# Softmax division moved from the probabilities to a pair's output, and both heads' transposes put back to back

## The chip, the cores and the metric

One core of a Trainium2 chip runs the whole kernel. The metric is the device time of one execution in microseconds (us), on the slowest core, which here is the only one.

## What is computed

The reference is a two-layer transformer block with modulated layer norms. Layer 0 is retention attention and a routed mixture of experts, layer 1 is causal softmax attention with 16 heads of 64 over 4 batches of 1024 rows and a feed-forward part on values quantised to 4 bits. The change is in layer 1's attention alone:

```
q = jnp.einsum('qdh,bcd->bhcq', Q, x) * sq
k = jnp.einsum('qdh,bcd->bhcq', K, x) * sq
v = jnp.einsum('vdh,bcd->bhcv', V, x) * sv
att = jnp.einsum('bhcq,bhCq->bhcC', q, k) / d_query
att = jnp.where(causal, att, -jnp.inf)
p = jax.nn.softmax(att, axis=-1)
y = jnp.einsum('bhcC,bhCv->bhcv', p, v)
z = jnp.einsum('dvh,bhcv->bcd', W, y) * (math.sqrt(d_embed / d_value) / num_heads)
```

A softmax row can be divided by its sum before the product with v or after it: y is linear in p.

## The kernel before, in words

The stages follow each other: layer 0 fills the first 815 us or so, layer 1's attention runs from there to about 2067 us, and the quantised feed-forward part is the rest. The kernel is written engine by engine, and semaphores (`a["max"]`, `a["exp"]` and so on) tie the queues together; each engine runs its own list in the order written. Attention takes a batch at a time (`attention_batch`), and in a batch the 16 heads in eight pairs (`pairs_of_batch`): a first pair, a loop of three times two pairs, a last pair. A pair has eight steps, one for each tile of 128 queries; step s works on the s + 1 key tiles that the causal mask leaves.

In a pair, PE does at step s the scores of both heads (`scores_of`, L1246) into PSUM banks 0 and 1 (head 0) and 2 and 3 (head 1); transposes of the probabilities of tile s - 1 (`turn_probs`, L1278) into bank 4 for head 0 and bank 5 for head 1, at most four key tiles at a time; and the values of tile s - 2 (`values_of`, L1264), which gather in banks 6 and 7. DVE takes the masked maximum out of the score banks into SBUF (L1606), ACT makes the exponentials in place and sums them (L888), and DVE takes the reciprocal of each sum (L1618) and scales the row by it (L1621). The transposes wait for that. DVE copies head 0's transposed tiles out of bank 4 (L496), ACT copies head 1's out of bank 5 (L498). From the sixth step on the values stand between the two halves of the transposes.

The next pair's projections are done inside a pair, one at a time through bank 6: q and k in two halves each at steps 6 and 7 (`project_next`, L1215), and v's two halves in the pair that uses them, at its steps 0 and 1 (L1218). ACT and DVE take turns to copy them out (L515, L517). `take_y` (L876, ACT) copies the finished values to `yT`. When the eight pairs are through, PE forms the output product over all of them (L1346), tile by tile: for each of the eight query tiles it sums the eight pairs, so the first half (bank 0) is done when the product is half through, and DVE's `update_group` (L465 to L477) adds it to the residual and takes the norm statistics while PE does the second half. SP loads each pair's weights (`load_pair`), and POOL's part in this stage is small: inverse deviations (L301, L304) and, after the first batch, the rows for the feed-forward part (L747).

The order between engines that matters here, for the probabilities of one head:

```
scores (PE) -> masked max (DVE) -> exponential, sum (ACT)
   -> reciprocal, scaling (DVE) -> transposes (PE) -> copy (DVE or ACT) -> values (PE)
```

Of the kernel before, what the change touches and what calls it, by code (L numbers as in the profile page):

```python
# [17 lines left out]
ds = bass.ds  # L18
# [53 lines left out]
def block_model_kernel(nc, io, out):  # L72
    ctx = ExitStack()
    with ctx:
# [114 lines left out]
        denom = carve3(2 * TB)  # L189
        inv_den = carve3(2 * TB)  # L190
        mask_row = carve3(T)
# [54 lines left out]
        wT_dram = nc.dram_tensor("wT_dram", (2 * B, P, GW), F32).ap()  # L246
        delta_g = sb("delta_g", [P, GT, D])
# [17 lines left out]
        a = sems("a_", "xn xnT hT w0 w1 wz proj q_sb k_sb v_sb s max exp inv norm pT even odd pv y z delta x bn mv")  # L265
# [216 lines left out]
        PIECES_BEFORE = [sum(2 * (1 + k // GT) for k in range(i)) for i in range(TB + 1)]  # L482
        PIECES = PIECES_BEFORE[TB]

        def take_turned(eng, n, i, hh, prev, half=None):

            done = a[("even", "odd")[hh]]
            for half in range(1 + i // GT) if half is None else (half,):
                w = min(GW, (i + 1) * P - half * GW)
                eng.wait_ge(a["pT"], ONE + PIECES * n + PIECES_BEFORE[i] + 2 * half + hh + 1)  # L490
                if half == 0:

                    eng.wait_ge(a["pv"], ONE + TB * n + i - 1 + (i == 0 and not prev))
                to = probsT[:, 2 * (i % 2) + hh, half * GW:half * GW + w]
                if hh == 0:
                    eng.tensor_copy(to, bank(4)[:, 0:w]).then_inc(done, 1)  # L496
                else:
                    eng.activation(to, bank(5)[:, 0:w], ACT.Copy).then_inc(done, 1)  # L498
# [5 lines left out]
        AHEAD = ((TB - 2, 0), (TB - 2, 1), (TB - 1, 0), (TB - 1, 1))  # L504
        OWN = {0: 4, 1: 5}
# [35 lines left out]
        def _(sp):  # L541
# [83 lines left out]
            sp.dma_start(w_raw[:, 6 * P:6 * P + FI], io["w_down"]).then_inc(f["w"], 16)  # L625
            with sp.Fori(0, B) as b:
                with sp.Fori(0, AP // 2 - 1) as i:
                    for parity in range(2):
                        sp.wait_ge(a["proj"], ONE + len(PROJECTIONS) * (AP * b + 2 * i + parity + 1))
                        load_pair(2 * i + parity + 2, parity)  # L630
                for parity in range(2):
                    sp.wait_ge(a["proj"], ONE + len(PROJECTIONS) * (AP * b + AP - 2 + parity + 1))
                    load_pair(parity, parity)
# [23 lines left out]
        def _(pool):  # L657
# [69 lines left out]
            with pool.Fori(0, B) as b:  # L727
                rstd_of_batch(pool, 3, b)
# [3 lines left out]
                for g in range(NG):  # L732
# [5 lines left out]
                    for step, (to, in0, in1, op) in enumerate((  # L738
# [8 lines left out]
                        pool.tensor_tensor(to, in0, in1, op).then_inc(f["xn"] if step < 3 else f["rows"], 1)  # L747


        @block.scalar  # L750
        def _(act):
# [118 lines left out]
            def attention_batch(b, first, next_b):  # L870
# [8 lines left out]
                def pair(n, p, parity, prev, next_turn):  # L879
                    for step in range(TB):  # L880

                        between = step > GT
                        for hh in range(2):
                            u = 2 * step + hh
                            w = (step + 1) * P
                            act.wait_ge(a["max"], ONE + 2 * TB * n + u + 1)
                            row = probs[:, 2 * (step % 2) + hh, 0:w]
                            act.activation(row, row, ACT.Exp, bias=neg_max[:, u:u + 1], scale=-1.0,  # L888
                                           accum_out=denom[:, u:u + 1]).then_inc(a["exp"], 1)
                            if hh == 0:  # L890
                                if next_turn is not None and (step, 0) in AHEAD:
                                    take_projection(act, n + 1, 1 - parity, AHEAD.index((step, 0)), 6)
                                if between:
                                    take_turned(act, n, step - 1, 1, prev, 0)
                        if step:
                            take_turned(act, n, step - 1, 1, prev, 1 if between else None)
                        elif prev:
                            take_turned(act, n - 1, TB - 1, 1, True)
                            take_projection(act, n, parity, OWN[0], 6)
                        if prev and step == 1:  # L900
                            take_y(n - 1, p - 1, 1)
                        if step == GT + 1:
                            take_y(n, p, 0)
                    if next_turn is None:
                        take_turned(act, n, TB - 1, 1, True)
                        if next_b is not None:
                            modulate(next_b)
                        take_y(n, p, 1)
                        if next_b is not None:
                            first_pair(next_b)  # L910

# [61 lines left out]
        def _(pe):  # L973
# [233 lines left out]
            def attention_batch(b, first, next_b):  # L1207
# [14 lines left out]
                def project_next(n, turn, parity, m):  # L1222

                    if m == 0:
                        pe.wait_ge(a["y"], ONE + 2 * (n - 1) + 1)
                    else:
                        name, g = PROJECTIONS[m - 1]
                        pe.wait_ge(a[name + "_sb"], ONE + 2 * n + g + 1)
                    project(n, turn, parity, m, 6)

                def scores_of(n, parity, i, prev):
# [7 lines left out]
                    for hh in range(2):  # L1239
                        head = slice(hh * AD, (hh + 1) * AD)  # L1240

                        if i or prev:
                            pe.wait_ge(a["max"], ONE + 2 * TB * n + 2 * (i - 1) + hh + 1)
                        for at in range(0, (i + 1) * P, GW):
# [5 lines left out]
                def values_of(n, parity, i, part=None):  # L1250


# [544 lines left out]
```

## Time and profile before

| | us |
|---|---|
| median of 3 runs | 2274.14 (2274.0 to 2281.21) |
| profiled execution | 2276.97 |
| its span from first to last instruction | 2275.2 |

| engine | busy us | share of the span |
|---|---|---|
| PE, matmuls | 1869.4 | 82% |
| DVE | 1561.1 | 69% |
| ACT | 1049.4 | 46% |
| POOL | 234.5 | 10% |

The span's mean granted TensorE clock is 0.914 of full speed; in most of layer 1's attention it is full. Busy shares are means over stages with different limits, so they say which engine to look at and not what a change is worth. In rows of a timeline the first number is the start and the second the duration, both in us, and the bracket gives the idle time ahead of the instruction with the engine, buffer and line that ended it. PE's durations overlap, since matmuls are pipelined: how long a group holds PE is read from its start to the start of the next. `banks` is PSUM, `arena` is SBUF.

### The profile page before, as it was taken

What the parts mean: (1) busy time and instruction counts of PE and PEld (TensorE: products, weight loads), DVE (VectorE), ACT (ScalarE), POOL (GpSimd) and SP (SyncE); (2) the same over time, 40 slices, a digit from 0 to 9 for tenths busy, and PEclk for the clock granted to TensorE, in tenths of its full rate; (3) what the DMA queues carried; (4) which work ended last, traced back from release to release, by engine and by line L of the source; (5) the groups of instructions that cost most, each with busy time, mean ns of one, the idle gap of its engine ahead of it and who ended that gap; (6) DMA issues with size and microseconds to landing.
All of it is one profiled execution on the core that took longest, in us unless ns stands there. A gap on an engine that the chain in (4) does not pass through costs nothing.

```text
span 2275.2 us, 41878 instructions
## 1 busy us (share of the span) xinstructions
PE 1869.4 (82%) x13153; PEld 1128.1 (50%) x13153; DVE 1561.1 (69%) x3767; ACT 1049.4 (46%) x2162; POOL 234.5 (10%) x219
## 2 busy tenths in 40 slices
PE   5888342399989889999899999899998999996545
PEld 2555221022222246666666666666666566665434
DVE  5667888033323358887587888588875878788996
ACT  2333021266766735555355555355553555551211
POOL 2444813000000000000010000000000000002210
PEclk9999665688999989999999999999999999997777
DMA  3000055988778300000000000000000000000000
GB/s 100 1 0 0 4 92 102 112 94 91 83 88 94 39 30 8 4 7 7 5 5 8 3 7 4 6 8 4 7 4 8 5 5 7 7 4 1 14 9 14
DMA packets 43121, 62.22 MB, mean 27 GB/s; under 512 B 3410, under 2 KB 23699, under 8 KB 42884
## 3 DMA queue, kind: packets, MB, share of 16 engines
q1 hardware_dynamic: 43012, 60.84, 18.5%
q8 instruction: 60, 0.98, 0.2%
q14 instruction: 49, 0.40, 0.1%
HBM read 53.28 MB, written 7.34 MB: 27 GB/s over the span
## 4 chain that ended last, share of the span: by engine, by line
PE 55%; DVE 19%; issue 12%; DMA 8%; POOL 2%; ACT 2%; SPq 1%; DVEq 1%; ACTq 0%; POOLq 0%
PE banks L1246 12%; PE banks L1278 12%; PE banks L1264 11%; DMA arena<-wT_dram 7%; PE banks L1215 5%; PE banks L1135 3%; PE banks L1346 3%; PE banks L1126 2%; DVE arena L1606 2%; DVE arena L314 2%; DVE arena L496 2%; PE banks L1218 1%; SPq L595 1%; PE banks L1158 1%; ACT arena L850 1%
## 5 line engine op out<-in xcount | busy, mean ns | idle before, releaser
L888 ACT ACTIVATE arena<-arena 128x640 f32<-128x640 f32 (+7 forms) x512 | 393.7, 769 | 484.4 <-DVE arena L1606 484.4
L1606 DVE CUSTOM_DVE_ANT_0 arena<-banks,arena 128x640 f32<-128x640 f32 (+7 forms) x512 | 367.2, 754 | 69.5 <-PE banks L1246 63.7
L1278 PE MATMUL banks<-const,arena 128*128 128x128 f32 x2304 | 346.2, 284 | 33.8 <-DVE arena L496 31.9
L1246 PE MATMUL banks<-arena 64*128 64x512 f32 (+3 forms) x1536 | 337.5, 528 | 15.1 <-DVE arena L1606 11.1
L1264 PE MATMUL banks<-arena 128*64 128x128 f32 x4608 | 316.8, 279 | 17.5 <-DVE arena L517 9.0
L1278 PEld LDWEIGHTS banks<-const,arena 128*128 128x128 f32 x2304 | 250.3, 142 | 145.5 <-issue 74.7
L496 DVE COPY arena<-banks 128x512 f32<-128x512 f32 (+3 forms) x384 | 213.4, 556 | 131.4 <-PE banks L1278 131.2
L1264 PEld LDWEIGHTS banks<-arena 128*64 128x64 f32 x4608 | 249.1, 137 | 106.9 <-issue 72.2
L850 ACT ACTIVATE arena<-banks 128x1024 f32<-128x1024 f32 x256 | 247.2, 1022 | 107.4 <-PE banks L1126 105.1
L1563 DVE SCALAR_TENSOR_TENSOR arena<-banks,const,arena 128x512 f32 (+1 forms) x128 | 95.4, 750 | 276.7 <-PE banks L1135 189.8
L1621 DVE TENSOR_SCALAR arena<-arena 128x640 f32<-128x640 f32 (+7 forms) x512 | 268.9, 525 | 18.2
L1246 PEld LDWEIGHTS banks<-arena 64*128 64x128 f32 x1536 | 149.6, 189 | 142.0 <-issue 106.2
L498 ACT ACTIVATE arena<-banks 128x512 f32<-128x512 f32 (+3 forms) x384 | 183.1, 477 | 62.2 <-PE banks L1278 62.2
L1135 PE MATMUL banks<-arena 128*32 128x512 f32 x1024 | 143.2, 632 | 43.9 <-DVE arena L1563 43.5
L1126 PE MATMUL banks<-arena 99*128 (+1 forms) x512 | 151.9, 401 | 19.9 <-ACT arena L850 15.0
L1215 PE MATMUL banks<-arena 128*128 128x512 f32 x256 | 137.1, 625 | 4.1 <-ACT arena L876 2.2
L1126 PEld LDWEIGHTS banks<-arena 99*128 99x128 bf16 x512 | 33.7, 99 | 173.2 <-ACT arena L850 82.0
L301 POOL TENSOR_TENSOR rstd<-meanvar,eps 128x8 f32 (+1 forms) x16 | 6.1, 379 | 1037.9 <-DVE meanvar L334 1026.6
L888 ACT ACTIVATION_READ_ACCUMULATOR arena<-arena 128x1 f32 x512 | 96.3, 188 | 0.0
L1390 PE MATMUL banks<-const,arena 128*128 128x128 f32 (+1 forms) x96 | 24.3, 405 | 84.0 <-DVEq L1683 84.0
L517 DVE COPY arena<-banks 128x512 f32<-128x512 f32 x96 | 65.7, 684 | 30.5 <-PE banks L1215 26.1
L1618 DVE RECIPROCAL arena<-arena 128x1 f32<-128x1 f32 x512 | 79.8, 156 | 2.9 <-ACT arena L888 2.4
(168 smaller groups left out, 2119.4 us busy)
## 6 DMA issues: line engine op xcount, KB each, us to landing
arena<-wT_dram SPq DMA_DIRECT2D x64, 512.0 KB, 23.1
arena<-in_qkv SPq DMA_DIRECT2D x34, 192.0 KB, 2.3
arena<-parts_dram SPq DMA_DIRECT2D x48, 128.0 KB, 5.8
parts_dram<-arena SPq DMA_DIRECT2D x8, 384.0 KB, 2.6
x<-in_x SPq DMA_DIRECT2D x4, 512.0 KB, 9.5
wT_dram<-arena SPq DMA_DIRECT2D x8, 256.0 KB, 2.1
out<-x SPq DMA_DIRECT2D x8, 256.0 KB, 2.3
arena<-in_r_const SPq DMA_DIRECT2D x1, 1536.0 KB, 6.7
```

Source lines behind the costliest of these rows:

```text
L496: eng.tensor_copy(to, bank(4)[:, 0:w]).then_inc(done, 1)
L498: eng.activation(to, bank(5)[:, 0:w], ACT.Copy).then_inc(done, 1)
L850: act.activation(hidden[:, u, :], banks[:, 2 * (u % 2):2 * (u % 2) + 2, :].rearrange("p n t -> p (n t)"), ACT.Gelu).then_inc(e["gelu"], 1)
L888: act.activation(row, row, ACT.Exp, bias=neg_max[:, u:u + 1], scale=-1.0, accum_out=denom[:, u:u + 1]).then_inc(a["exp"], 1)
L1126: last = pe.matmul(bank(2 * (u % 2) + n), w1_stack[0:KST, pair * P:(pair + 1) * P], stack_flat[0:KST, ds(cj, 1), :].rearrange("k o t -> k ...
L1135: last = pe.matmul(bank(4 + half)[32 * n:32 * n + 32, :], w2_pairs[:, 4 * half + n, :], hidden[:, 2 * half + n // 2, n % 2 * GW:(n % 2 + 1 ...
L1215: last = pe.matmul(bank(to), w_qkv[:, parity, which, :], hT[:, g, :], start=True, stop=True)
L1246: last = pe.matmul(bank(2 * hh + at // GW)[:, 0:w], q_pair[head, parity, i * P:(i + 1) * P], k_pair[head, parity, at:at + w], start=True, ...
L1264: last = pe.matmul(bank(6 + i // GT)[hh * AD:(hh + 1) * AD, i % GT * P:(i % GT + 1) * P], v_pair[:, parity, kk, hh * AD:(hh + 1) * AD], pr ...
L1278: last = pe.transpose(bank(4 + hh)[:, kk % GT * P:(kk % GT + 1) * P], probs[:, 2 * (i % 2) + hh, kk * P:(kk + 1) * P], ident)
L1606: dve.tensor_tensor_reduce(out=probs[:, 2 * (step % 2) + hh, 0:w], in0=banks[:, 2 * hh:2 * hh + 2, :].rearrange("p n t -> p (n t)")[:, 0:w ...
L1621: dve.tensor_scalar(row, row, inv_den[:, u:u + 1], None, ALU.mult).then_inc(a["norm"], 1)
```

## The change

The exponentials are transposed and multiplied with v undivided. Of each pair's 16 sums DVE takes one reciprocal (`invert`, 128x16). PE transposes that (`turn_inverses`), ACT copies it to SBUF (`take_inverses`), SP writes it to DRAM (`inv_dram`) and reads it back spread over the 64 partitions of each head (`spread_inverses`, `scale_y`), and POOL multiplies the pair's `yT` by it in two halves of 128x512 (`scale_values`). The output product waits for that multiply pair by pair, with pairs in its outer loop and tiles in its inner one.

On PE the transposes of both heads stand back to back and the values behind them. For tiles of more than four key tiles, head 0's first four go to bank 4 and the others to bank 5, and then head 1's go to the same banks. ACT now copies head 0, ahead of the step's exponentials, and DVE head 1. All six projections of the next pair move to steps 0 to 3 and to the score banks 1 and 3, which the scores first need at step 4. The mask row and `scale_y` lie in layer 0's modulation rows. POOL's `feed_rows` of the later batches stands in a loop of its own behind the scaling.

The core of the diff:

```diff
+        def turn_bank(i, hh, q):
+            return 4 + (hh if i < GT else q)
...
-        AHEAD = ((TB - 2, 0), (TB - 2, 1), (TB - 1, 0), (TB - 1, 1))
-        OWN = {0: 4, 1: 5}
+        AHEAD = {0: (0, 1), 1: (2, 3), 2: (4,), 3: (5,)}
+        AHEAD_BANKS = (1, 3)
...
+            def spread_inverses(n):
+
+                sp.wait_ge(a["inv_sb"], ONE + n + 1)
+                sp.dma_start(inv_dram[ds(n, 1)].rearrange("o u q -> (o u) q"), inv_T[0:2 * TB, :]).then_inc(a["bc_out"], 16)
+                sp.wait_ge(a["bc_out"], ONE + 16 * n + 16)
+                sp.wait_ge(a["scaled"], ONE + 2 * n)
+                for hh in range(2):
+                    sp.dma_start(scale_y[hh * AD:(hh + 1) * AD, :].rearrange("v (t q) -> v t q", q=P),
+                                 inv_dram[ds(n, 1)].rearrange("o (t h) q -> o h t q", h=2)[:, hh].broadcast_to([AD, TB, P])).then_inc(a["bc"], 16)
...
+                    for half in range(2):
+                        cols = slice(half * GW, (half + 1) * GW)
+                        pool.wait_ge(a["y"], ONE + 2 * (AP * b + p) + half + 1)
+                        pool.tensor_tensor(yT[:, p, cols], yT[:, p, cols], scale_y[:, cols], ALU.mult).then_inc(a["scaled"], 1)
...
                         if i or prev:
                             pe.wait_ge(a["max"], ONE + 2 * TB * n + 2 * (i - 1) + hh + 1)
+                        if i == GT and hh == 0:
+                            if next_turn is not None:
+                                pe.wait_ge(a["v_sb"], ONE + 2 * n + 4)
...
+                    for q in range(1 + i // GT):
+
+                        before = COPIES_BEFORE[i]
+                        if hh == 1 and i >= GT:
+                            pe.wait_ge(a["t0_sb"], ONE + COPIES * n + before + q + 1)
...
                         elif step:
+                            turn_probs(n, step - 1, 0, prev)
+                            turn_probs(n, step - 1, 1, prev)
                             if step >= 2:
                                 values_of(n, parity, step - 2)
...
-                for t in range(TB):
-                    for p in range(AP):
+                for p in range(AP):
+                    pe.wait_ge(a["scaled"], ONE + 2 * AP * b + 2 * p + 2)
+                    for t in range(TB):
...
-                            dve.reciprocal(inv_den[:, u:u + 1], denom[:, u:u + 1]).then_inc(a["inv"], 1)
-                            row = probs[:, 2 * (step % 2) + hh, 0:(step + 1) * P]
-                            dve.wait_ge(a["inv"], ONE + 2 * TB * n + u + 1)
-                            dve.tensor_scalar(row, row, inv_den[:, u:u + 1], None, ALU.mult).then_inc(a["norm"], 1)
```

How the order moves, on the two engines that wait for each other. First PE in a loop pair at step 5, from the scores' end to the values of tile 3 (and, before, the second half of the transposes); a row is a line, an operation with its shape, the semaphores waited for and a count. Before:

```order
L1246 MATMUL banks<-arena 128x256
L1276 REGISTER_ALU [waits a_norm]
L1278 MATMUL banks<-const,arena 128x128 [waits a_even]
L1278 MATMUL banks<-const,arena 128x128 x3
L1278 MATMUL banks<-const,arena 128x128 [waits a_odd,a_norm]
L1278 MATMUL banks<-const,arena 128x128 x3
L1264 MATMUL banks<-arena 64x128 [waits a_odd,a_even]
L1264 MATMUL banks<-arena 64x128 x7
L1276 REGISTER_ALU
L1278 MATMUL banks<-const,arena 128x128 [waits a_even]
L1278 MATMUL banks<-const,arena 128x128 [waits a_odd]
```

And with the change (L1339 is the transpose, L1317 the value product, `a_t0_sb` ACT's copy of head 0, `a_t1_sb` DVE's of head 1):

```order
L1302 MATMUL banks<-arena 128x256
L1335 REGISTER_ALU [waits a_exp]
L1339 MATMUL banks<-const,arena 128x128 [waits a_t0_sb]
L1339 MATMUL banks<-const,arena 128x128 x3
L1339 MATMUL banks<-const,arena 128x128 [waits a_t1_sb]
L1329 REGISTER_ALU [waits a_exp]
L1339 MATMUL banks<-const,arena 128x128 [waits a_t0_sb]
L1339 MATMUL banks<-const,arena 128x128 x3
L1329 REGISTER_ALU
L1339 MATMUL banks<-const,arena 128x128 [waits a_t0_sb]
L1317 MATMUL banks<-arena 64x128 [waits a_t1_sb,a_t0_sb]
L1317 MATMUL banks<-arena 64x128 x7
```

The value product has moved from between the transposes to behind them, and head 1's transposes now wait for the copy of head 0's.

Then PE in a loop pair from step 3's values to the first scores of step 4. Before:

```order
L1264 MATMUL banks<-arena 64x128 [waits a_odd,a_even]
L1264 MATMUL banks<-arena 64x128 x3
L1278 MATMUL banks<-const,arena 128x128 [waits a_even,a_norm]
L1278 MATMUL banks<-const,arena 128x128 x2
L1278 MATMUL banks<-const,arena 128x128 [waits a_odd,a_norm]
L1278 MATMUL banks<-const,arena 128x128 x2
L1243 REGISTER_ALU [waits a_k_sb,a_q_sb]
L1246 MATMUL banks<-arena 128x512 [waits a_max]
L1246 MATMUL banks<-arena 128x128
```

With the change (L1262 is the v projection):

```order
L1339 MATMUL banks<-const,arena 128x128 [waits a_t1_sb,a_exp]
L1339 MATMUL banks<-const,arena 128x128 x2
L1317 MATMUL banks<-arena 64x128 [waits a_t1_sb,a_t0_sb]
L1317 MATMUL banks<-arena 64x128 x3
L1262 MATMUL banks<-arena 128x128 [waits a_inv_sb,a_k_sb]
L1262 MATMUL banks<-arena 128x128 x3
L1294 REGISTER_ALU [waits a_k_sb,a_q_sb]
L1302 MATMUL banks<-arena 128x512 [waits a_v_sb,a_max]
L1302 MATMUL banks<-arena 128x128
```

The sixth projection has come in directly ahead of step 4's scores, and these wait for its copy (`a_v_sb`).

Last DVE in a loop pair, the second half of step 5. Before:

```order
L1606 ISA arena<-banks,arena 128x768 [waits a_s,a_pT]
L1606 ISA arena 128x1
L490 REGISTER_ALU
L493 REGISTER_ALU [waits a_pT]
L496 COPY arena<-banks 128x512 [waits a_pv]
L490 REGISTER_ALU
L496 COPY arena<-banks 128x128 [waits a_pT]
L1618 RECIPROCAL arena<-arena 128x1 [waits a_exp]
L1621 TENSOR_SCALAR arena<-arena 128x768 [waits a_inv]
L1618 RECIPROCAL arena<-arena 128x1 [waits a_exp]
L1621 TENSOR_SCALAR arena<-arena 128x768 [waits a_inv]
```

With the change (L1658 is the masked maximum, L510 the copy):

```order
L1658 ISA arena<-banks,mod_rows 128x768 [waits a_s,a_pT]
L1658 ISA arena 128x1
L502 REGISTER_ALU
L505 REGISTER_ALU [waits a_pT]
L510 COPY arena<-banks 128x512 [waits a_pv]
L502 REGISTER_ALU
L510 COPY arena<-banks 128x128 [waits a_pT]
```

The reciprocals and scalings behind the copies are gone.

## Rows read from the trace of the kernel before

**Rows 1.** Busy time by engine in one steady pair: span, engines with instruction counts, granted clock, DMA share, GB/s.
```profile
1312.07:1347.72 35.65, 34.42 (x290) 23.02 (x289) 28.79 (x81) 20.41 (x49) 0.00 (x0) 1.00 0.02 6
```

**Rows 2.** Costliest groups of the page: count, busy us, mean ns, idle before.
```profile
L1621 DVE TENSOR_SCALAR arena<-arena 128x640 f32<-128x640 f32 (+7 forms) x512 | 268.9, 525 | 18.2
```

**Rows 3.** Timeline of PE, steady pair: start, duration, operation, count, [idle before <-releaser].
```profile
1324.39 1.47 PE L1246 MATMUL banks<-arena 64*128 64x512 f32 x8
1325.93 0.88 PE L1264 MATMUL banks<-arena 128*64 128x128 f32 x12
1326.73 1.09 PE L1278 MATMUL banks<-const,arena 128*128 128x128 f32 x8
1327.76 1.57 PE L1246 MATMUL banks<-arena 64*128 64x512 f32 x8
1329.25 1.09 PE L1278 MATMUL banks<-const,arena 128*128 128x128 f32 x8
1330.28 1.09 PE L1264 MATMUL banks<-arena 128*64 128x128 f32 x16
1332.09 0.44 PE L1278 MATMUL banks<-const,arena 128*128 128x128 f32 x2 [0.72 <-DVE arena L496]
```

**Rows 4.** Timeline of DVE, PE and ACT: copies out of transposes' banks.
```profile
1331.35 0.69 DVE L496 COPY arena<-banks 128x512 f32<-128x512 f32 x1
...
1421.13 1.09 PE L1278 MATMUL banks<-const,arena 128*128 128x128 f32 x8
...
1422.26 0.60 ACT L498 ACTIVATE arena<-banks 128x512 f32<-128x512 f32 x1 [1.37 <-PE banks L1278]
```

**Rows 5.** Timeline of PE and DVE: last value projections of a batch's first pair.
```profile
1429.62 1.95 PE L1218 MATMUL banks<-arena 128*128 128x128 f32 x16
1431.40 1.84 PE L1346 MATMUL banks<-arena 128*128 128x128 f32 x15
...
1431.60 0.69 DVE L517 COPY arena<-banks 128x512 f32<-128x512 f32 x1 [1.09 <-PE banks L1218]
```

**Rows 6.** Timeline of PE, last pair of batch 0, its steps 5 to 7 and end.
```profile
1086.25 2.30 PE L1246 MATMUL banks<-arena 64*128 64x512 f32 x8
1088.48 1.09 PE L1278 MATMUL banks<-const,arena 128*128 128x128 f32 x8
...
1092.30 0.44 PE L1278 MATMUL banks<-const,arena 128*128 128x128 f32 x2 [1.70 <-DVE arena L496]
...
1097.43 0.66 PE L1278 MATMUL banks<-const,arena 128*128 128x128 f32 x4 [0.71 <-DVE arena L496]
...
1103.26 0.87 PE L1278 MATMUL banks<-const,arena 128*128 128x128 f32 x6 [0.76 <-DVE arena L496]
1104.87 0.88 PE L1264 MATMUL banks<-arena 128*64 128x128 f32 x12 [0.74 <-ACT arena L498]
```

**Rows 7.** Timeline of DVE, between batch 1 and batch 2: residual updates, first max.
```profile
1438.89 0.69 DVE L465 TENSOR_TENSOR delta_g<-banks,mod_rows 128x512 f32<-128x512 f32 x1 [6.59 <-PE banks L1346]
...
1445.90 0.69 DVE L465 TENSOR_TENSOR delta_g<-banks,mod_rows 128x512 f32<-128x512 f32 x1 [3.93 <-PE banks L1346]
...
1452.53 0.29 DVE L1606 CUSTOM_DVE_ANT_0 arena<-banks,arena 128x128 f32<-128x128 f32 x1 [3.14 <-issue]
```

**Rows 8.** DMA issues: count, KB each, median us from issue to landing.
```profile
arena<-wT_dram SPq DMA_DIRECT2D x64, 512.0 KB, 23.1
...
wT_dram<-arena SPq DMA_DIRECT2D x8, 256.0 KB, 2.1
```

**Rows 9.** Timeline of DVE and POOL, POOL's row feeding beside an attention pair.
```profile
1143.98 0.68 DVE L1606 CUSTOM_DVE_ANT_0 arena<-banks,arena 128x512 f32<-128x512 f32 x1
...
1146.64 1.35 DVE L1621 TENSOR_SCALAR arena<-arena 128x512 f32<-128x512 f32 x1
...
1143.81 1.15 POOL L747 TENSOR_TENSOR arena<-x,meanvar 128x512 f32 x1
...
1146.43 1.27 POOL L747 TENSOR_TENSOR arena<-arena,mod_rows 128x512 f32<-128x512 f32 x1 [0.18 <-POOL arena L747]
```

More of the change, by code:

```diff
@@ L747, in _ @@
                         pool.tensor_tensor(to, in0, in1, op).then_inc(f["xn"] if step < 3 else f["rows"], 1)
+            scale_values(0)
+            rstd_of_batch(pool, 3, 0)
+            feed_rows(0)
+            with pool.Fori(1, B) as b:
+                scale_values(b)
+                rstd_of_batch(pool, 3, b)
+            with pool.Fori(1, B) as b:
+                feed_rows(b)
         @block.scalar
@@ L1222, in project_next, with turn_inverses, scores_of @@
                 def project_next(n, turn, parity, m):
-                    if m == 0:
-                        pe.wait_ge(a["y"], ONE + 2 * (n - 1) + 1)
-                    else:
[L1227 to L1231, printed above, removed]
+                    if m >= 2:
+                        name, g = PROJECTIONS[m - 2]
+                        pe.wait_ge(a[name + "_sb"], ONE + 2 * n + g + 1)
+                    else:
+                        pe.wait_ge(a["max"], ONE + 2 * TB * (n - 1))
+                    if m == 5:
+                        pe.wait_ge(a["inv_sb"], ONE + n - 1)
+                    project(n, turn, parity, m, AHEAD_BANKS[m % 2])
+                def turn_inverses(n, to):
+                    pe.wait_ge(a["inv"], ONE + n + 1)
+                    pe.transpose(bank(to)[0:2 * TB, 0:P], inv_den, ident).then_inc(a["inv_T"], 1)
+                def scores_of(n, parity, i, prev, next_turn):
                     if i == 0 and not prev:
@@ L1303, in pair @@
                                 values_of(n - 1, 1 - parity, TB - 1)
[L1304 to L1311 removed]
+                        if next_turn is not None:
+                            for m in AHEAD.get(step, ()):
+                                project_next(n + 1, AP // 2 * b + next_turn, 1 - parity, m)
+                        if prev and step == 2:
+                            if next_turn is not None:
+                                pe.wait_ge(a["k_sb"], ONE + 2 * n + 4)
+                            turn_inverses(n - 1, AHEAD_BANKS[1])
                     if next_turn is None:
[L1313 to L1315 removed]
+                        turn_probs(n, TB - 1, 0, True)
+                        values_of(n, parity, TB - 2)
+                        turn_probs(n, TB - 1, 1, True)
                         if next_b is not None:
@@ L1622, in pair @@
[L1622 to L1626 removed]
+                            take_turned(dve, n - 1, TB - 1, 1, True)
+                            invert(n - 1, 1 - parity)
@@ L1627, in pair @@
+                        if next_turn is not None:
+                            for m in AHEAD.get(step, ()):
+                                if m not in TAKEN_BY_SCALAR:
+                                    if m == 5 and prev:
+                                        dve.wait_ge(a["pv"], ONE + TB * n)
+                                    take_projection(dve, n + 1, 1 - parity, m, AHEAD_BANKS[m % 2])
+                        elif next_b is not None and step in (GT - 1, GT):
                             norm_group(dve, 2, a, next_b, step - GT + 1)
```

203 lines of the change are left out of this document (99 added, 104 removed).

## The prediction, as it was made

> **What bounds the kernel now.** I read the shares by engine, then one pair of heads in the steady part of layer-1 attention, then PE's timeline there, then the edges of a batch. In a steady pair, 35.65 us long, PE is busy 34.42 at full granted clock; DVE is busy 28.79, ACT 20.41, POOL 0, and the DMA share is 0.02 [rows 1]. So PE's queue sets the pair, and DVE, whose scaling (L1621, 512 pieces, 268.9 us, 8.4 a pair) the change takes away [rows 2], has some 7 us a pair to spare. Cheaper DVE work pays only where PE waits for it. PE's timeline [rows 3] shows how much that is. Unblocked, step 5's scores take 1329.25 − 1327.76 = 1.49 (six tiles, so some 0.22 a tile, 1.27 for five), eight transposes 1327.76 − 1326.73 = 1.03, twelve value passes 1326.73 − 1325.93 = 0.80, so sixteen 1.02. Blocked, the sixteen at 1330.28 end 1332.09 − 1330.28 = 1.81 later, 0.79 too much: the next transposes wait for DVE's copy out of their bank. The scores at 1324.39 take 1.54, 0.27 too much. The rest comes in pieces under 0.35. Priced in this way PE has 33.65 of work in a pair, and **about 2.0 of waits is all that can be won**.
>
> **The change in a steady pair** (24 of them: six in each of four batches).
> 1. The DVE reciprocals and scalings, off PE's limit: 0 for themselves. What they delayed, the copies for which PE waits, is in the 2.0; I let all of it go, since every place is reordered.
> 2. Transposes of both heads back to back save a few changes of matmul kind; a small transpose of the reciprocals is added. Both are about 0.1: together 0.
> 3. **The bank hand-over.** From the fifth query tile on (i = 4 to 7), head 0 now takes both banks 4 and 5, and head 1's transposes follow directly, behind ACT's copy of head 0 out of the same bank. Before, each head had its own bank, and the scores or values stood between a bank's halves. The price: eight transposes at 1421.13 have their last start near 1421.95; ACT's copy starts at 1422.26, 0.31 later, and takes 0.60 [rows 4]. I take 0.33. From a copy's end to PE's restart it is 1332.09 − 1331.35 − 0.69 = 0.05 [rows 3, 4]. The fourth transpose of head 0 starts 0.38 into its group, so head 1 may start at 0.38 + 0.33 + 0.60 + 0.05 = 1.36. By itself PE would be there after i + 1 transposes of 0.11: 0.60, 0.71, 0.82, 0.93. Waits 0.76, 0.65, 0.54, 0.43, sum 2.4; for i = 7 the second bank's copy ends some 0.15 after PE wants it: 2.5. No other PE work lies in the gap, as the value product now stands behind both heads. Queued behind the copy on ACT are the step's two exponentials; PE wants their results only behind head 1's transposes, the values and the next scores, well over 3 us later by the prices above: 0.
> 4. **The last projection.** All six projections of the next pair now run in steps 0 to 3, in score banks 1 and 3, and step 4's scores, first to need those banks, wait for DVE's copy of the sixth, issued directly ahead of them. The nearest row: sixteen v passes from 1429.62 to 1431.40, so the last starts near 1431.29; DVE's copy starts at 1431.60 and takes 0.69 [rows 5]. So 0.31 + 0.69 + 0.05 = 1.05, of which some 0.2 would pass anyhow: 0.86.
> 5. After that wait, step 4's two heads come staggered into DVE's masked max (0.68 each at 512 columns [rows 9]), and step 5's scores wait for it. The blocked scores at 1324.39 are the nearest row, 0.27: I take 0.3 (0 to 0.6).
>
> Sum: 2.5 + 0.86 + 0.3 − 2.0 = **+1.65 a pair, +40 in 24**. Bounds: the hand-over 2.3 to 3.7 (ACT free at once, or held by an exponential), step 4 0.8 to 1.3, kept old waits 0 to 1: +1.1 to +4.6 a pair.
>
> A rule beside it: the Trainium skill, Perfetto Trace Analysis, section on matmuls in the part on tensor performance, wants independent matmul groups to rotate through different PSUM banks, so that one group is emptied while the next runs. This change goes against that rule where head 1 follows head 0 into the same bank. The rows agree with it: the 0.72 wait in rows 3 is that of a group put into a bank not yet emptied. With banks rotated as that rule wants, the 2.5 would fall away and a pair would gain 0.85.
>
> **The edges of a batch** (four of each).
> 6. First pair: it takes on the next pair's two v projections (1.78 for 16 passes [rows 5]), step 4's wait and three hand-overs (1.9); its short early steps have waits into which the projections fall. An estimate between these: +1 (−2 to +4), **+4**.
> 7. Last pair: it loses the v projections (−1.8) and waits 1.70, 0.71, 0.76 and 0.74, and 1088.48 − 1086.25 − 1.49 = 0.74 in its scores [rows 6], 4.65 together, most behind DVE's scaling; four hand-overs come in, 2.5, and 0.3 of stagger. At its end, values stand between the two heads and hide one hand-over. −3.7; with waits under 0.5 that go as well −4.5 (−7 to −2): **−18**.
> 8. Output product: it now runs pair by pair over all tiles, both of its banks end together, and DVE's residual update of the first half no longer lies under the second half. Before, the first update started at 1438.89, the second at 1445.90 when PE was done, and the next batch's first max at 1452.53 [rows 7]. From the second update to that max are 6.63 us, 3.14 of them idle: an update takes at most 3.5, I take 3.1. After the product there are now two in a row. Between batches part of that falls into the idle time, +2.3 each; after the last batch the whole 3.1 stands in the way: **+10** (0 to +16).
> 9. The new way at a batch's end: reciprocals, transpose, ACT copy, DMA out, DMA back, two POOL multiplies. The nearest DMA to DRAM lands 2.1 us after issue (256 KB [rows 8]), a 128x512 POOL multiply takes 1.27 [rows 9]: 0.3 + 0.3 + 2.1 + 2.3 + 2 × 1.3, with waits 8 to 10 us. The product, from 1431.40 [rows 5] to 1445.90 [rows 7], covers it with the share of the seven earlier pairs, 7/8 of 14.5, 12.7. Inside a batch a whole pair covers it. So 0; without the cover it is rival C. SP now waits for the reciprocals ahead of each weight load, but that weight is wanted a pair later: 0.
>
> Sum 40 + 4 − 18 + 10 = **+36**: the profiled execution's 2276.97 becomes 2313. That execution lies 2.8 above the median of the runs shown, 2274.14: against the median I forecast **2310 us**, 1.6% slower.
>
> **Rivals.**
> A. Faster: the hand-over is mostly hidden. If ACT is quicker to start than in rows 4, or PE's queue runs so far ahead that the transposes lose nothing, a turn costs 0.2, not 0.6. Then 28 pairs save 4 × 0.42: −47, and with the sum −11: 2263. The turning point is a hand-over wait of some 0.3 a turn. For it: the old waits of 2.0 go surely, and DVE is relieved by over 8 us a pair [rows 2]. Against it: the 0.31 and 0.60 of rows 4 are met in a row, with ACT idle before. Chance 0.18.
> B. No change: the new waits just replace the old ones (a hand-over near 0.3, or two thirds of that with step 4's wait hidden): 2274. Chance 0.10.
> C. The batch-end chain is late: should each DMA take 10 us, in pieces as small as these, the chain is 24 against a cover of 12.7 in the last batch, and of 18 in the others, where the next pair's projections (three times the 1.78 of rows 5) lie in between: 11 + 3 × 6 = +29: 2339. For it: wide reads in this kernel land after 23.1 us, though with 512 KB [rows 8]. Chance 0.05.
> D. POOL's multiplies stretch DVE. The scaling beside a POOL multiply took 1.35 [rows 9], against a mean of 0.525 [rows 2]. If the masked max and the copies suffered alike, two POOL pieces a pair cost 1.65 on DVE, and if all of that reached PE, 32 × 1.65 = +53: 2363. Against it: the 128x512 max that lies inside the POOL piece of 1143.81 still took 0.68 [rows 9], and DVE has slack. Chance 0.05. The Trainium skill, GPSIMD Engine Reference, section on specifications, says that POOL shares its SBUF interfaces with VectorE and collides with instructions in a 2-port mode or with two SBUF inputs. By that rule the max, which reads one input from PSUM, is spared, and the rows say the same.
>
> **How the numbers follow.** Forecast 0.62, A 0.18, B 0.10, C 0.05, D 0.05. A difference of 0.3%, some 7 us, is about what a measurement of this kernel can tell from none. Faster: A, 0.18. Same: B, 0.10. Slower: forecast, C and D, 0.72. The forecast's own range, from the bounds of the pair and of the edges, not all at one end together, is 2285 to 2340. The range reaches down over B and into the upper part of A, leaving out the rest of A and D: 2268 to 2340.
>
> **What would show it.** Right: a steady pair near 37.3 us; head 1's transposes of tiles 4 to 7 with idle of 0.4 to 0.8 before them, put down to ACT's copy; step 4's scores with 0.8 put down to DVE's projection copy; no wait for the copies or scaling that wait now; DVE under 21 us a pair; two residual updates in a row after the output product; no wait on the multiplies. Wrong: a pair under 35.65, meaning a hand-over under 0.3; or PE waiting at the output product for POOL (C); or masked maxima over 1 us at 512 columns (D).

## The result and the profile after

| | before | changed |
|---|---|---|
| median, us | 2274.6 | 2311.83 |
| ratio to before, 95% interval | | 1.0153 (1.0128 to 1.0178) |
| profiled execution, us | 2276.97 | 2311.57 |
| its span, us | 2275.2 | 2309.5 |
| first masked maximum of attention at, us | 822.78 | 826.12 |
| from there to the end, us | 1452.4 | 1483.4 |
| a steady pair, us | 35.65 | 37.50 |

By the ratio the change makes the kernel 1.5% slower; the medians, that of before now of four runs, lie 37 us apart. Layer 0, which the change leaves alone, ends at another time in every execution (the first maximum lies between 817 and 835 us in the nine profiles of this study), while in a given kernel the pairs of the loop mostly repeat to some 0.1 us. So the traces are compared from the first masked maximum to the end: there the change costs 31.0 us, and the other 3.3 of the two spans' difference is layer 0's.

The engines' busy times of the changed kernel, from its page:

```profile
PE 1870.3 (81%) x13185; PEld 1125.2 (49%) x13185; DVE 1263.7 (55%) x2775; ACT 1063.1 (46%) x2194; POOL 311.3 (13%) x283
```

DVE has lost 297 us of work and PE has the same, in a longer span: the work taken away was not what the kernel waits for. One steady pair, by the same view as [rows 1]:

```profile
1327.02:1364.51 37.49, 34.71 (x291) 23.06 (x290) 19.66 (x48) 20.85 (x50) 2.50 (x2) 1.00 0.08 19
```

PE's busy time is that of before within 0.3, DVE's falls from 28.79 to 19.66, the clock is full in both, and the pair is 1.85 longer. The waits of PE's instructions in this stretch (engine, line and what it waited for; us in total, times, longest):

```profile
PE banks L1339 <- ACT arena L508: 1.9, 4, 0.7
PE banks L1302 <- DVE arena L530: 0.9, 1, 0.9
```

And PE's timeline at the places, where [rows 3] showed it before (start, duration, line, operation, count, idle before and its releaser):

```profile
1343.04 1.16 PE L1262 MATMUL banks<-arena 128*128 128x128 f32 x8
1345.07 1.45 PE L1302 MATMUL banks<-arena 64*128 64x512 f32 x8 [0.88 <-DVE arena L530]
1346.45 1.09 PE L1339 MATMUL banks<-const,arena 128*128 128x128 f32 x8
...
1348.28 1.57 PE L1302 MATMUL banks<-arena 64*128 64x512 f32 x8
1349.78 0.76 PE L1339 MATMUL banks<-const,arena 128*128 128x128 f32 x5
1351.20 0.77 PE L1339 MATMUL banks<-const,arena 128*128 128x128 f32 x5 [0.66 <-ACT arena L508]
1351.90 1.09 PE L1317 MATMUL banks<-arena 128*64 128x128 f32 x16
1352.92 1.78 PE L1302 MATMUL banks<-arena 64*128 64x512 f32 x8
1354.63 0.88 PE L1339 MATMUL banks<-const,arena 128*128 128x128 f32 x6
1355.98 0.88 PE L1339 MATMUL banks<-const,arena 128*128 128x128 f32 x6 [0.47 <-ACT arena L508]
```

Head 0's five transposes start at 1349.78, head 1's at 1351.20, 1.42 later; when its five transposes are issued, PE only waits for ACT to empty bank 4. PE idles 0.88 ahead of step 4's scores, until DVE has copied the sixth projection. The 0.72 that the transposes waited in [rows 3] is gone. Step 4's scores, 1.54 there, now take 1346.45 − 1345.07 = 1.38, and step 5's take 1349.78 − 1348.28 = 1.50, as the unblocked 1.49 of before.

### The profile page after: what moved, and what is told of

It is laid out like the page before. It is cut to its first block, busy times and chain, and to the rows that moved or that the text cites. A ratio compares the mean times of both kernels' runs of the same rounds, so it can differ in the third digit from the quotient of the medians.

```text
span 2309.5 us, 41485 instructions
## 1 busy us (share of the span) xinstructions
PE 1870.3 (81%) x13185; PEld 1125.2 (49%) x13185; DVE 1263.7 (55%) x2775; ACT 1063.1 (46%) x2194; POOL 311.3 (13%) x283
## 4 chain that ended last, share of the span: by engine, by line
PE 59%; DVE 14%; issue 10%; DMA 8%; ACT 5%; POOL 2%; SPq 1%; DVEq 0%; ACTq 0%; POOLq 0%
PE banks L1302 13%; PE banks L1317 13%; PE banks L1339 13%; DMA arena<-wT_dram 7%; PE banks L1259 5%; ACT arena L508 3%; PE banks L1262 3%; PE banks L1179 3%; PE banks L1170 2%; PE banks L1400 2%; DVE arena L320 1%; SPq L608 1%; PE banks L1202 1%; ACT arena L890 1%; DVE arena L530 1%
## 5 line engine op out<-in xcount | busy, mean ns | idle before, releaser
L1658 DVE CUSTOM_DVE_ANT_0 arena<-banks,mod_rows 128x640 f32<-128x640 f32 (+7 forms) x512 | 370.1, 756 | 340.5 <-PE banks L1302 327.5
L1339 PE MATMUL banks<-const,arena 128*128 128x128 f32 x2304 | 337.4, 283 | 59.9 <-ACT arena L508 59.9
L508 ACT ACTIVATE arena<-banks 128x512 f32<-128x512 f32 (+3 forms) x384 | 174.5, 489 | 398.6 <-PE banks L1339 398.6
L1302 PE MATMUL banks<-arena 64*128 64x512 f32 (+3 forms) x1536 | 324.4, 519 | 35.8 <-DVE arena L530 24.3
L1339 PEld LDWEIGHTS banks<-const,arena 128*128 128x128 f32 x2304 | 245.3, 141 | 204.5 <-issue 113.7
L1317 PE MATMUL banks<-arena 128*64 128x128 f32 x4608 | 308.1, 278 | 1.7 <-DVE arena L510 1.7
L1317 PEld LDWEIGHTS banks<-arena 128*64 128x64 f32 x4608 | 246.4, 136 | 44.5 <-issue 44.5
L756 POOL TENSOR_TENSOR arena<-arena,mod_rows 128x512 f32<-128x512 f32 x64 | 80.1, 1272 | 1130.9 <-DMA mod_rows<-inv_dram 1130.9
L510 DVE COPY arena<-banks 128x512 f32<-128x512 f32 (+3 forms) x384 | 201.2, 552 | 48.6 <-PE banks L1339 47.6
L1302 PEld LDWEIGHTS banks<-arena 64*128 64x128 f32 x1536 | 143.5, 186 | 166.2 <-issue 142.8
L528 ACT ACTIVATE arena<-banks 128x512 f32<-128x512 f32 x96 | 57.2, 596 | 89.2 <-PE banks L1259 84.5
L1262 PE MATMUL banks<-arena 128*128 128x128 f32 x512 | 72.7, 286 | 0.0
```

The lines of the kernel that those rows point to most:

```text
L508: eng.activation(to, frm, ACT.Copy).then_inc(a["t0_sb"], 1)
L510: eng.tensor_copy(to, frm).then_inc(a["t1_sb"], 1)
L1262: last = pe.matmul(bank(to)[:, k * P:(k + 1) * P], hT[:, g, k * P:(k + 1) * P], w_qkv[:, parity, which, :], start=True, stop=True)
L1302: last = pe.matmul(bank(2 * hh + at // GW)[:, 0:w], q_pair[head, parity, i * P:(i + 1) * P], k_pair[head, parity, at:at + w], start=True, ...
L1317: last = pe.matmul(bank(6 + i // GT)[hh * AD:(hh + 1) * AD, i % GT * P:(i % GT + 1) * P], v_pair[:, parity, kk, hh * AD:(hh + 1) * AD], pr ...
L1339: last = pe.transpose(bank(turn_bank(i, hh, q))[:, kk % GT * P:(kk % GT + 1) * P], probs[:, 2 * (i % 2) + hh, kk * P:(kk + 1) * P], ident)
```

## The experiments

Every kernel was timed against the kernel before. "To the end" is the time from the first masked maximum to the end in its profile.

| kernel | median, us | ratio to before, 95% interval | steady pair, us | to the end, us |
|---|---|---|---|---|
| before | 2274.6 | 1 | 35.65 | 1452.4 |
| changed | 2311.83 | 1.0153 (1.0128 to 1.0178) | 37.50 | 1483.4 |
| e1_values_between | 2243.56 | 0.9847 (0.9822 to 0.9871) | 35.3 | 1420.4 |
| e2_proj_early | 2280.57 | 1.0007 (0.9988 to 1.0026) | 36.47 | 1453.1 |
| e3_z_by_halves | 2295.94 | 1.0082 (1.0058 to 1.0106) | 37.50 | 1476.9 |
| e4_no_scale_chain | 2306.89 | 1.0135 (1.0109 to 1.016) | 37.50 | 1483.6 |
| e5_before_no_division | 2257.83 | 0.99 (0.9871 to 0.993) | 35.4 | 1435.6 |
| e6_combined | 2206.76 | 0.9688 (0.9664 to 0.9711) | 34.30 | 1384.2 |
| e7_order_alone | 2257.79 | 0.9911 (0.9884 to 0.9938) | 35.55 | 1433.0 |

The medians of e1 to e4 stand beside runs of the kernel before at 2280.14 on the same chip, those of e5 and e6 beside 2277.44, that of e7 beside 2279.35; the ratios allow for it.

### e1_values_between: the values between the heads' transposes

```diff
                         if step == 0 and prev:
                             turn_probs(n - 1, TB - 1, 0, True)
-                            turn_probs(n - 1, TB - 1, 1, True)
                             values_of(n - 1, 1 - parity, TB - 2)
+                            turn_probs(n - 1, TB - 1, 1, True)
+                        elif step > GT:
+                            turn_probs(n, step - 1, 0, prev)
+                            values_of(n, parity, step - 2)
+                            turn_probs(n, step - 1, 1, prev)
```

> The changed kernel with one thing undone: from the fifth query tile on, and at step 0 for the tile of the pair before, the value product stands between head 0's and head 1's transposes again; banks, copying engines, projections and scaling stay as changed. Theory (bank hand-over): the value product of 12 to 28 passes (0.8 to 1.7 us) covers the 0.4 to 0.8 us in which ACT empties head 0's bank, so the idle before head 1's transposes goes, a steady pair falls from 37.5 to about 35.0 us and the kernel by 31 x 2.5 = 78, to about 2234 us. Rival 1 (the copies are late whatever stands between, or the wait moves to the values): a pair stays above 36.5 and the time above 2280. Rival 2 (the added pair time is POOL or DMA contention): no change, 2312.

PE's timeline of the same step 5:

```profile
1327.16 0.77 PE L1339 MATMUL banks<-const,arena 128*128 128x128 f32 x5
1327.86 1.09 PE L1317 MATMUL banks<-arena 128*64 128x128 f32 x16
1328.88 0.77 PE L1339 MATMUL banks<-const,arena 128*128 128x128 f32 x5
1329.58 1.78 PE L1302 MATMUL banks<-arena 64*128 64x512 f32 x8
...
1340.07 1.06 PE L1339 MATMUL banks<-const,arena 128*128 128x128 f32 x8 [0.21 <-ACT arena L929]
```

The step's transposes and values take 1329.58 − 1327.16 = 2.42 where the changed kernel needs 1352.92 − 1349.78 = 3.14, with the same banks and the same copying engines. The four waits for ACT's copy are gone. To the end it is 63.0 us less, not 78: a pair falls by 2.2, not 2.5, and one new wait of 0.21 shows, for ACT's exponential of the widest row at the next pair's step 0. The bank hand-over was the cost; both rivals fall.

### e2_proj_early: the sixth projection ahead of head 1's transposes

```diff
                         elif step:
                             turn_probs(n, step - 1, 0, prev)
+                            if step == 3 and next_turn is not None:
+                                project_next(n + 1, AP // 2 * b + next_turn, 1 - parity, 5)
                             turn_probs(n, step - 1, 1, prev)
...
+                        if step == 3 and next_turn is not None:
+                            if prev:
+                                dve.wait_ge(a["pv"], ONE + TB * n)
+                            take_projection(dve, n + 1, 1 - parity, 5, AHEAD_BANKS[1])
                         if step:
                             take_turned(dve, n, step - 1, 1, prev)
```

The old places of the sixth projection and its copy are left out in exchange.

> The changed kernel with the sixth projection (v's second half) put between head 0's and head 1's transposes of step 3 instead of at the step's end, and its copy ahead of DVE's copy of head 1. Theory (the scores of step 4 wait for that copy): head 1's transposes and the values, 0.9 to 1.0 us, now lie over the 1.05 us of the copy, the 0.88 before step 4's scores goes to 0.1 or less, 28 pairs x 0.85 = -24: about 2288 us. Rival (step 4's scores would then wait as long for the masked maximum of step 3): the wait is put down to L1658 and the time stays above 2305.

```profile
1337.71 1.06 PE L1262 MATMUL banks<-arena 128*128 128x128 f32 x8
1338.60 0.49 PE L1339 MATMUL banks<-const,arena 128*128 128x128 f32 x3
1339.02 0.66 PE L1317 MATMUL banks<-arena 128*64 128x128 f32 x8
1339.72 1.45 PE L1302 MATMUL banks<-arena 64*128 64x512 f32 x8
```

Step 4's scores now start 2.01 after the projection does, where the changed kernel has 2.03, but here transposes and values fill that time. A pair takes 1.03 less, and to the end it is 30.3 less, somewhat more than the 24 expected. The rival's wait for the masked maximum does not show.

### e3_z_by_halves: the output product in two halves

```diff
-                for p in range(AP):
-                    pe.wait_ge(a["scaled"], ONE + 2 * AP * b + 2 * p + 2)
-                    for t in range(TB):
+                for half in range(NG):
+                    for p in range(AP):
+                        pe.wait_ge(a["scaled"], ONE + 2 * AP * b + 2 * p + half + 1)
+                        for t in range(GT * half, GT * half + GT):
...
```

> The changed kernel with the output product done in two halves of four tiles, pairs inside each, so that its first half is done when the product is half through; each half waits for the multiplies of that half. Theory (two residual updates in a row cost 2.3 between batches): -2.3 x 3 between batches; in the last batch the first half meets the last multiply about 2.5 us too early and gains 0 to 1; together -7 to -8, 2304 us. Rival C (the scaling chain is late at every batch end): PE waits at the eighth pair of the first half in every batch, 2 us or more each, and the time stays at 2310 to 2320.

DVE's residual updates and the next batch's first maximum, first of the changed kernel, between batches 0 and 1:

```profile
1139.90 0.69 DVE L471 TENSOR_TENSOR delta_g<-banks,mod_rows 128x512 f32<-128x512 f32 x1 [12.71 <-PE banks L1400]
...
1142.79 0.66 DVE L471 TENSOR_TENSOR delta_g<-banks,mod_rows 128x512 f32<-128x512 f32 x1
...
1146.26 0.29 DVE L1658 CUSTOM_DVE_ANT_0 arena<-banks,mod_rows 128x128 f32<-128x128 f32 x1 [0.21 <-issue]
```

and of this experiment:

```profile
1142.47 0.69 DVE L471 TENSOR_TENSOR delta_g<-banks,mod_rows 128x512 f32<-128x512 f32 x1 [6.46 <-PE banks L1401]
...
1149.62 0.69 DVE L471 TENSOR_TENSOR delta_g<-banks,mod_rows 128x512 f32<-128x512 f32 x1 [4.17 <-PE banks L1401]
...
1153.12 0.29 DVE L1658 CUSTOM_DVE_ANT_0 arena<-banks,mod_rows 128x128 f32<-128x128 f32 x1 [0.21 <-issue]
```

From the product's end to the next maximum the changed kernel takes 6.36 (from 1139.90), this one 3.50 (from 1149.62). The three stretches from the last pair's first maximum to the next batch's get 2.0, 2.1 and 2.2 us shorter. In the last batch the first half meets the last multiply too early: of its end, PE's waits hold this row:

```profile
PE banks L1401 <- POOL arena L756: 1.4, 1, 1.4
```

To the end it is 6.5 less, near the 7 to 8 expected; between batches nothing waits for POOL. By the medians, which include layer 0, the step from 1.0153 to 1.0082 is larger than that, 16 us, but the nearest ends of their intervals lie only 5 us apart.

### e4_no_scale_chain: no DMA and no multiply

```diff
-                    pool.wait_ge(a["bc"], ONE + 32 * (AP * b + p + 1))
...
-                        pool.tensor_tensor(yT[:, p, cols], yT[:, p, cols], scale_y[:, cols], ALU.mult).then_inc(a["scaled"], 1)
+                        pool.sem_inc(a["scaled"], 1)
```

`spread_inverses` does nothing in it, and ACT no longer waits for the DMA out. Reciprocal, small transpose and ACT's copy stay.

> The changed kernel without the way of the reciprocals to the output: no DMA out or back and no POOL multiplies, so the division is left out of the result; reciprocal, small transpose and ACT's copy stay. Theory (the way is covered by a pair, or by the output product at a batch's end): within 4 us of the changed kernel, 2308 to 2316. Rivals C and D (late chain, or POOL and DMA slowing DVE or PE): 15 to 50 us faster, 2260 to 2297.

To the end 1483.6 against 1483.4, the pair the same to 0.01: the DMAs and the multiplies cost nothing here. What the steps that stay cost, this run does not show. The median is 1.1 below the expected range, and layer 0 ended 9 us earlier in this profile than in that of the changed kernel. In the changed kernel the DMAs back land 4.1 us after issue in the median and a multiply takes 1272 ns:

```profile
L756 POOL TENSOR_TENSOR arena<-arena,mod_rows 128x512 f32<-128x512 f32 x64 | 80.1, 1272 | 1130.9 <-DMA mod_rows<-inv_dram 1130.9
...
mod_rows<-inv_dram SPq DMA_DIRECT2D x64, 256.0 KB, 4.1
```

### e5_before_no_division: the division's move by itself

The kernel before, with these lines left out and `turn_probs` waiting for `a["exp"]`:

```diff
-                            dve.reciprocal(inv_den[:, u:u + 1], denom[:, u:u + 1]).then_inc(a["inv"], 1)
...
-                            dve.tensor_scalar(row, row, inv_den[:, u:u + 1], None, ALU.mult).then_inc(a["norm"], 1)
```

> The kernel before with DVE's reciprocals and scalings left out and the transposes waiting for the exponentials instead (so the softmax division is left out of the result, and nothing takes its place); order, banks and projections as before. This prices the division's move by itself. Theory (the copies for which PE waits were late because of the scalings ahead of them on DVE): most of the 2.0 us of waits of a steady pair goes, 35.65 to about 34.2, and some 4 us of each last pair: 1.4 x 28 + 4 x 4 = -55, about 2220 us. Rival (DVE's copies are late behind the masked maxima, not behind the scalings): a pair stays above 35.2, the time above 2255, and the 0.7 wait before the second half of the transposes remains.

Step 5 again, in a pair that begins at 1305.35:

```profile
1324.00 1.09 PE L1264 MATMUL banks<-arena 128*64 128x128 f32 x16
1325.71 0.44 PE L1278 MATMUL banks<-const,arena 128*128 128x128 f32 x2 [0.61 <-DVE arena L496]
```

And DVE's timeline at the same place:

```profile
1323.20 0.96 DVE L1606 CUSTOM_DVE_ANT_0 arena<-banks,arena 128x768 f32<-128x768 f32 x1 [1.17 <-PE banks L1246]
...
1324.09 0.95 DVE L1606 CUSTOM_DVE_ANT_0 arena<-banks,arena 128x768 f32<-128x768 f32 x1
...
1324.97 0.69 DVE L496 COPY arena<-banks 128x512 f32<-128x512 f32 x1
```

The 0.72 of [rows 3] is still 0.61 with no scaling on DVE. Pairs take 35.1 to 35.7, on average a quarter of a microsecond less; to the end it is 16.9 less, not 55. **My theory fell here and the rival held**: DVE idles 1.17 until the scores come, then does the two masked maxima, and only then the copy. The copy is late because the maxima stand ahead of it, not because of the scalings. While that order stays, the freed 8 us of DVE a pair buy little.

### e6_combined: the three edits together

> The changed kernel with all three edits: values between the heads' transposes, the sixth projection early, the output product in halves. Theory (three separate waits of PE): the gains add up. From the start of attention to the end the changed kernel took 1483 us, and alone the edits gave -63, -30 and -6.5: 1384, or about 2207 us in all, some 3% faster than the kernel before; a steady pair 34.3. Rival (behind the waits removed another one stands, such as ACT's exponentials, of which 0.2 a pair showed with the first edit): gains add up to less than 75, a pair stays above 35.0, and the time is over 2235.

It took 2206.76, with 2207 expected, and to the end 99.2 less than the changed kernel, where the edits alone gave 63.0 + 30.3 + 6.5 = 99.8. A steady pair, and PE's waits between 1200 and 1350 us, four pairs and a bit:

```profile
1319.59:1353.89 34.30, 34.13 (x292) 23.06 (x291) 19.57 (x50) 20.73 (x50) 2.51 (x2) 1.00 0.10 21
```

```profile
PE banks L1339 <- ACT arena L929: 0.4, 2, 0.2
```

PE is busy 34.13 of 34.30. This version is 3.1% faster than the kernel before, and 4.5% faster than the changed one.

### e7_order_alone: the same order with the division on DVE

```diff
+                        for hh in range(2):
+                            u = 2 * step + hh
+                            dve.wait_ge(a["exp"], ONE + 2 * TB * n + u + 1)
+                            dve.reciprocal(inv_den[:, u:u + 1], denom[:, parity, u:u + 1]).then_inc(a["inv"], 1)
+                            row = probs[:, 2 * (step % 2) + hh, 0:(step + 1) * P]
+                            dve.wait_ge(a["inv"], ONE + 2 * TB * n + u + 1)
+                            dve.tensor_scalar(row, row, inv_den[:, u:u + 1], None, ALU.mult).then_inc(a["scaled"], 1)
```

This stands behind DVE's copy of head 1 in every step; turned reciprocals, DMAs and multiplies are gone.

> The combined kernel of the run before with the division put back on DVE: a reciprocal and a scaling for every row of probabilities ahead of the transposes, no reciprocals turned, no DMA, no POOL multiplies; PE's order as in the combined kernel. This tells what the order is worth without the division's move. Theory (the old kernel's waits came from its order, and the division's move relieves only DVE): DVE is busy some 29 of 34 to 35 us, the transposes at step 0 wait some 0.7 to 1.2 us a pair for the scaling of the widest row, a pair takes 35.0 to 35.6 and the kernel 2230 to 2248. Rival (with values between the transposes the scaling is in everyone's way, so the order needs the division's move): several waits for L-lines of the scaling, a pair over 36.5 and the time above 2275.

A pair, and the wait at the step 0 that follows it:

```profile
1339.32:1374.82 35.50, 33.93 (x290) 22.91 (x289) 28.94 (x81) 20.81 (x49) 0.00 (x0) 1.00 0.02 6
```

```profile
1374.18 1.09 PE L1321 MATMUL banks<-const,arena 128*128 128x128 f32 x8 [1.53 <-DVE arena L1672]
```

One wait, 1.53, for the scaling of the widest row, longer than the 0.7 to 1.2 expected; the pair of 35.55 is within its range. The kernel's 2257.79 is 10 us above the expected range, and 48.8 to the end above the combined kernel: 24 pairs × 1.25 = 30 of it in the steady pairs, 7 in the first pairs and 13 in the last pairs with their products, for which I did not allow enough. So order (with its banks, copying engines and projections) and division each give little alone (from 1452.4: −19.4 for this order with the division on DVE in this place, −16.9 for the division left out of the old order) and 68.2 together.

## Why the prediction came out

The time, 2310 against 2311.83, is closer than its terms, by luck. Taken from the starts of the pairs in the two traces:

| term | forecast | measured |
|---|---|---|
| steady pairs, 24 | +1.65 each, +40 | +1.85 each, +44 |
| first pairs, 4 | +4 | −2.0, −2.7, −0.2, −2.1: −7 |
| last pairs with product and update, 3 | −4.5 + 2.3 each, −7 | −2.1, −2.5, −2.4: −7 |
| the last batch's end, with the feed-forward part | −4.5 + 3.1 | +0.5 |
| sum, attention to the end | +36 | +31 |
| layer 0 | 0 | +3.3 in these two profiles |

- **Bank hand-over (step 3), right in kind, a little too large.** Forecast start to start 1.36; in the trace 1.42, 1.35 and 1.42, and the idle rows 0.66, 0.47 and 0.44 fall with the number of head 0's transposes as worked out. e1 takes the wait away by putting work into the gap and gives 2.2 a pair back, not 2.5: five transposes by themselves take 1327.86 − 1327.16 = 0.70 there, where I put 0.60. The rule of the Trainium skill, Perfetto Trace Analysis, section on matmuls, that independent groups rotate through different banks, speaks against the change, and the trace agrees: without the rotation PE idles 1.9 us a pair. e1 shows another cure where all eight banks are taken: it keeps the bank and puts other matmuls between.
- **Last projection (step 4), right:** 0.86 forecast, 0.88 in the row; e2 gave 1.03 a pair.
- **Stagger (step 5), not there:** step 5's scores take 1.50, unblocked. The 0.3 of this term is missing.
- **The old waits (step 1), gone, but not for the reason named, and smaller than 2.0.** I put them down to DVE's scaling ("what they delayed, the copies for which PE waits"). e5 leaves the scaling out and keeps the longest one (0.61 of 0.72). They go with the new order: e7 keeps the scaling, and its one wait a pair is another. Which part of the order does it was not tried by itself. With both new waits out a pair is 34.30 (e6), so some 1.4 came off the 35.65, not 2.0; my price of five score tiles, 1.27, was one that was too low (1.38 above). In the pair's sum 2.5 + 0.86 + 0.3 − 2.0 = 1.65 the runs put 2.2 + 1.03 + 0 − 1.4, about 1.85: four errors that nearly cancel. For the last pair (step 7, "most behind DVE's scaling") e5 says the same: from its first maximum to the next batch's first it saves 65.55 − 64.13 = 1.42, not 4.
- **First pairs (step 6), wrong in sign.** Forecast +4, measured −7. One thing I had left out is TensorE's clock. The stretch after the batch change, first of the kernel before (batch 3), then of the changed one (the second number is PE busy, the one ahead of the DMA share is the granted clock):

```profile
1762.00:1766.00 4.00, 0.73 (x5) 0.54 (x6) 3.10 (x15) 0.20 (x1) 0.00 (x0) 0.77 0.00 0
1766.00:1770.00 4.00, 4.00 (x14) 1.84 (x14) 3.09 (x14) 1.94 (x9) 0.00 (x0) 0.50 0.00 0
1770.00:1774.00 4.00, 4.00 (x20) 1.94 (x16) 2.54 (x10) 1.57 (x5) 0.00 (x0) 0.50 0.01 4
```

```profile
1787.00:1791.00 4.00, 3.72 (x10) 1.51 (x12) 3.16 (x16) 0.41 (x3) 0.48 (x2) 0.69 0.00 0
1791.00:1795.00 4.00, 4.00 (x15) 1.57 (x15) 2.08 (x7) 2.72 (x10) 1.36 (x1) 0.88 0.00 0
```

Before, PE is busy 0.73 of 4 us there and then runs 8 us at 0.50, the lower of its two levels (1.2 GHz). In the changed kernel the next pair's q and k projections stand between the scores of steps 0 and 1 and keep PE at work; the clock is back to 0.88 in the second stretch. So the first pairs got more work and still less time. All four, with the mean granted clock of each:

| first pair of | before, us, clock | changed, us, clock | e5, us, clock |
|---|---|---|---|
| batch 0 | 33.82, 0.90 | 31.81, 1.00 | 31.36, 0.95 |
| batch 1 | 33.45, 0.90 | 30.74, 0.99 | 31.09, 0.90 |
| batch 2 | 32.78, 0.88 | 32.61, 0.91 | 32.00, 0.86 |
| batch 3 | 32.78, 0.86 | 30.63, 0.97 | 31.38, 0.89 |

An estimate from these rows, time × (1 − clock) summed over the four, puts what the low clock costs at 15 us before and 4 with the change. The 11 between them are just what +4 and −7 lie apart, and batch 2, where the clock stays low, gains only 0.2. But the clock is not the only way to −7: e5 drops the division and leaves the projections where they were, and its four pairs are 7.0 shorter too, of which the same estimate gives the clock only 3. How the −7 of the change divides between the clock and the scalings that are gone was not tried by itself and stays open.

- **Output product (step 8), right:** two updates now stand in a row (e3: 2.1 a batch, forecast 2.3).
- **The chain (step 9), right but for the last batch.** Rivals C and D fall with e4, 0.2 us. What step 9 put at 0 is one wait of 0.9 in the last batch, where PE's output product waits for ACT's copy of the turned reciprocals, which e4 keeps:

```profile
PE banks L1400 <- ACT arena L954: 0.9, 1, 0.9
```

  Beside POOL's multiplies, a masked maximum took as long as the next one behind them:

```profile
1348.48 2.50 POOL L756 TENSOR_TENSOR arena<-arena,mod_rows 128x512 f32<-128x512 f32 x2 [34.99 <-DMA mod_rows<-inv_dram]
...
1350.11 0.96 DVE L1658 CUSTOM_DVE_ANT_0 arena<-banks,mod_rows 128x768 f32<-128x768 f32 x1 [1.27 <-PE banks L1302]
...
1350.99 0.95 DVE L1658 CUSTOM_DVE_ANT_0 arena<-banks,mod_rows 128x768 f32<-128x768 f32 x1
```

  The Trainium skill, GPSIMD Engine Reference, section on specifications, names the DVE instructions that collide with POOL; by that rule the maximum, with one of its two inputs from PSUM, is spared, and the trace agrees.

So the sum held because errors cancelled: a steady pair was 0.2 too cheap, 24 times, the last batch's end 2 too cheap, and the first pairs were 11 too dear in all; the 3.3 of layer 0, which no term had, made up most of what was left.

## What to carry to other kernels

When work is taken from an engine that does not set the pace, first ask which wait of the pacing engine it ends: leaving the division out altogether gave 17 us of 2275. Then price what was reordered to make room: a transpose group put directly behind the one whose bank it reuses waits out the copy (0.3 to start, 0.6 to run) unless other matmuls stand between, and a copy that the next instruction needs wants its source issued one group earlier. Three such edits of the order, with no work taken away, turned 1.5% slower into 3.1% faster.

## What was not expected of the hardware

Layer 0's end, read from the first maximum, moved by 18 us between profiles (817.0 to 835.0) for the same instructions, while the steady pairs of the changed kernel took 37.43 to 37.56 in every batch: a stretch that repeats tells a difference of 6.5 us that the medians alone leave open. The granted clock up to that maximum goes with it: 0.86 in the earliest profile (e4), 0.85 in that of the kernel before, 0.83 in the latest (e3); what moves the clock stays open. And after a batch change (batch 3 of the kernel before) PE ran its first 8 us of steady work at half clock, which no row of waits shows; only the granted clock by stretch does.
